# A two-layer graph kernel: last chunk's scores from centred features, supports moved into the attention, factor column on VectorE

## The edit

The last chunk's features are centred and clamped at zero without the factor 1/std, turned and multiplied for the scores, and the scores (three per node) are multiplied by 1/std afterwards; the features themselves get the factor later, for their store and the support. Three of these eight tiles are centred on ScalarE and five on VectorE. Chunk two's normalization and turning come one to three steps earlier in the last chunk of stage two, its score parts are made right behind stage two's last weight, and its score sums stand in three pieces around the last chunk's turning and scores. The 11 support tiles among the score sums and two behind them move behind attention units 0 to 6, which now hold 18. The factor column is copied by VectorE in place of GpSimd, one unit ahead. Two loads of stage two are issued in another order.

```diff
+        def drains_at(c):
+            return (3, 7, 11) if c == C1 - 1 else (3, 8, 13)
+        def elus_at(c):
+            return (6, 10, 14) if c == C1 - 1 else (6, 11, 16)
+        def ahead(c):
+            return 2 if c == C1 - 1 else 0
+        OVER_ACT, OVER_DVE = (0, 1, 4), (2, 3, 5, 6, 7)
...
-            sp.wait_ge(w_done, T // 2)
+            sp.wait_ge(w_done, T // 2 + 2)
+            factors(1)
+            sp.wait_ge(w_done, T - 4)
             rows8(0)
-            factors(1)
-            sp.wait_ge(w_done, T + 4)
+            sp.wait_ge(w_done, 2 * T - 10)
             factors(2)
...
-            def factor_column(n):
-                o, r = divmod(n, GU)
-                if n >= FB:
-                    pool.wait_ge(low_ready, n - FB + 1)
-                pool.tensor_copy(full[:, n % FB, :, F], g_all[:, o, unit_rows(n)]).then_inc(column_ready, 1)
...
             for n in range(2, NU):
                 high_part(n)
-                if n + 2 >= FB and n + 2 < NU:
-                    factor_column(n + 2)
...
+            last = h1_of[C1 - 1]
+            act.wait_ge(c_mean, 1)
+            act.wait_ge(w_done, C1 * T)
+            for k in OVER_ACT:
+                t = (C1 - 1) * Q2 + k
+                act.activation(last[:, k, :], xg[:, k, :], ACT.Relu, bias=shift[:, t:t + 1]).then_inc(over_act, 1)
             root1(C1 - 1)
-            for k in range(Q):
-                norm1(C1 - 1, k)
             keep_turned(NG - 2)
             keep_turned(NG - 1)
+            act.wait_ge(c_norm, C1)
+            act.wait_ge(x1_over, 2)
+            act.wait_ge(over_act, 2)
+            for k in range(Q):
+                t = (C1 - 1) * Q2 + k
+                act.activation(last[:, k, :], last[:, k, :], ACT.Copy, scale=rstd[:, t:t + 1]).then_inc(h1_ready, 1)
...
@@ score_parts
+                if c == C1 - 1:
+                    v.wait_ge(c_norm, C1)
...
+                else:
+                    step(v.tensor_tensor(ssum, s, rstd[:, tiles8(c)].unsqueeze(2).to_broadcast([P, Q2, H]), ALU.mult))
+                s = ssum
...
             low_of_turned(2 * (C1 - 2) + 1)
+            score_parts(C1 - 2)
             v.wait_ge(mm_done, C1 * T)
...
-            spread1(C1 - 1)
-            scale1(C1 - 1)
...
+            v.tensor_scalar(shift[:, rows], mean[:, rows], -0.5, None, ALU.mult).then_inc(c_mean, 1)
...
+            for k in OVER_DVE:
                 t = (C1 - 1) * Q2 + k
-                v.tensor_scalar(last[:, k, :], xg[:, k, :], mean[:, t:t + 1], 0.0, ALU.subtract, ALU.max).then_inc(x1_over, 1)
+                v.tensor_scalar(last[:, k, :], xg[:, k, :], shift[:, t:t + 1], 0.0, ALU.add, ALU.max).then_inc(x1_over, 1)
...
+            v.wait_ge(c_root, C1)
+            inverse(rows).then_inc(c_norm, 1)
+            score_parts(C1 - 1)
+            v.wait_ge(ht_turned, NG)
             for k in range(Q, Q2):
                 t = (C1 - 1) * Q2 + k
                 v.tensor_scalar(last[:, k, :], last[:, k, :], rstd[:, t:t + 1], None, ALU.mult).then_inc(h1_dve, 1)
-            score_parts(C1 - 2)
             low(C1 - 1, 0)
-            score_parts(C1 - 1)
             low(C1 - 1, 1)
...
+            def factor_column(n):
+                if n >= FB:
+                    v.wait_ge(low_ready, n - FB + 1)
+                step.free(v.tensor_copy(full[:, n % FB, :, F], g_all[:, n // GU, unit_rows(n)]))
             def whole_part(n):
...
+                step.settle(0)
                 v.tensor_tensor(full[:, n % FB, :, 0:F], h1f[:, unit_rows(n), :],
                                 g_all[:, o, unit_rows(n)].unsqueeze(2).to_broadcast([P, Q, F]), ALU.mult).then_inc(full_ready, 1)
+                if n + 1 < NU:
+                    factor_column(n + 1)
...
             def turn_features(q):
-                if q == NG - 1:
-                    pe.wait_ge(h1_dve, Q)
+                if q >= NG - 2:
+                    pe.wait_ge(over_act, 2 + q - (NG - 2))
+                    pe.wait_ge(x1_over, 2 if q == NG - 2 else 5)
...
-                    if c and j == 24:
+                    if c and j == (23 if c == C1 - 1 else 24):
                         turn_features(2 * (c - 1))
-                    if c and j == 29:
+                    if c and j == (27 if c == C1 - 1 else 29):
                         scores(2 * (c - 1))
                         turn_features(2 * (c - 1) + 1)
+                    if c == C1 - 1 and j == 30:
+                        scores(NG - 3)
...
-            scores(NG - 3)
             for c in range(C1 - 2):
                 score_sums(c).then_inc(part_summed, 1)
-            support(9)
+            score_sums(C1 - 2, 0, 4)
             turn_features(NG - 2)
             turn_features(NG - 1)
-            support(2)
+            score_sums(C1 - 2, 4, 6)
             scores(NG - 2)
             scores(NG - 1)
-            score_sums(C1 - 2).then_inc(part_summed, 1)
+            score_sums(C1 - 2, 6, 8).then_inc(part_summed, 1)
             score_sums(C1 - 1).then_inc(sums_done, 1)
...
-            support(3)
+            support(2)
             pe.wait_ge(d_out, 1)
...
-            support(5)
+            support(4)
...
             for n in range(NU):
                 attend(n)
-                if n < 2:
-                    support((27, 30, T)[n + 1] - (27, 30, T)[n])
+                if n < GU - 1:
+                    support((14, 18, 21, 24, 26, 28, 30, T)[n + 1] - (14, 18, 21, 24, 26, 28, 30, T)[n])
```

More of the change, by code:

```diff
@@ L237, in graph_layers @@
         c_norm, h1_ready, hi_ready, h2_ready = sem("c_norm_ready"), sem("c_h1_ready"), sem("c_hi_ready"), sem("c_h2_ready")
-        x1_over, h1_dve = sem("c_x1_over_mean"), sem("c_h1_dve")
+        x1_over, over_act, h1_dve = sem("c_x1_over_mean"), sem("c_over_act"), sem("c_h1_dve")
+        c_mean = sem("c_mean_ready")
         h1_stored, cleared, steps = sem("c_h1_stored"), sem("c_cleared"), sem("steps")
@@ L244, in graph_layers @@
         g_in, g_out, d_in, d_out = sem("e_g_in"), sem("e_g_out"), sem("e_d_in"), sem("e_d_out")
-        g_ready, column_ready = sem("e_g_ready"), sem("f_column_ready")
+        g_ready = sem("e_g_ready")
         half_in = [sem(f"f_half_in{k}") for k in range(FB)]
@@ L453, in _ @@
                 pool.dma_start(m16[:, rows, :], own[:, rows, :]).then_inc(wide_in[k], 16)
-            def factor_column(n):
-                o, r = divmod(n, GU)
-                if n >= FB:
-                    pool.wait_ge(low_ready, n - FB + 1)
-                pool.tensor_copy(full[:, n % FB, :, F], g_all[:, o, unit_rows(n)]).then_inc(column_ready, 1)
             def high_part(n):
                 o, r = divmod(n, GU)
-                pool.wait_ge(column_ready, n + 1)
                 pool.wait_ge(full_ready, n + 1)
                 pool.dma_start(xh[:, 0, o, unit_rows(n), :], full[:, n % FB, :, :]).then_inc(half_in[n % FB], 16)
[L469 to L472, removed]
             for n in range(2, NU):
                 high_part(n)
-                if n + 2 >= FB and n + 2 < NU:
-                    factor_column(n + 2)
             pool.wait_ge(t_ready, 1)
@@ L563, in norm1 @@
                         act.wait_ge(ht_turned, 2 * c)
-                    if c == C1 - 1:
-                        act.wait_ge(w_done, C1 * T)
                 act.activation(h1_of[c][:, k, :], xg[:, k, :], ACT.Relu, bias=shift[:, t:t + 1],
@@ L579, in keep_turned @@
                 act.wait_ge(ht_turned, q + 1)
-                if q == NG - 2:
-                    act.wait_ge(low_turned, q)
                 act.activation(turned_to(q), turn_bank(q), ACT.Copy).then_inc(ht_copied, 1)
@@ L605, in _ @@
                                    bias=nes[:, j:j + 1], scale=es2[:, j:j + 1]).then_inc(rel_done, 1)
-                    if c and j in (6, 11, 16):
-                        elu(c - 1, (j - 6) // 5)
-                    if c and j == 21:
+                    if c and j in elus_at(c):
+                        elu(c - 1, elus_at(c).index(j))
+                    if c and j + ahead(c) == 21:
                         root1(c - 1)
[L610 to L613, removed]
+                    if c and 24 <= j + ahead(c) < 28:
+                        norm1(c - 1, 2 * (j + ahead(c) - 24))
+                        norm1(c - 1, 2 * (j + ahead(c) - 24) + 1)
+                    if c and j + ahead(c) == 28:
                         if c == 1:
@@ L647, in high_part @@
                 act.wait_ge(full_ready, n + 1)
-                act.wait_ge(column_ready, n + 1)
                 act.activation(xh[:, 0, o, unit_rows(n), :], full[:, n % FB, :, :], ACT.Copy).then_inc(half_ready, 1)
@@ L872, in score_parts @@
                     step(v.tensor_tensor(ssum, ssum, s, ALU.add))
-                    s = ssum
+                else:
+                    step(v.tensor_tensor(ssum, s, rstd[:, tiles8(c)].unsqueeze(2).to_broadcast([P, Q2, H]), ALU.mult))
+                s = ssum
                 step(v.tensor_copy(to[:, :, 0:H], s))
@@ L905, in _ @@
                         score_parts(c - 2)
```

(62 more changed lines are left out.)

## The computation

```python
h = jnp.maximum(_layernorm(x, axis=-1), 0.0)
x = x + _L0_gnn_ref(h, adj, W, attn_src, attn_dst)     # masked attention over 4096 nodes, then elu
h = jnp.maximum(_layernorm(x, axis=-1), 0.0)
x = x + _L1_gnn_ref(h, adj, adj, gat_W, gat_a, ...)    # three heads and two GRU cells

def _gat_head(h, node_adj, edge_adj, W, a):
    hW = h @ W
    hp = (node_adj > 0).astype(hW.dtype) @ hW
    hm = (node_adj < 0).astype(hW.dtype) @ hW
    e_plus = leaky_relu(concatenate([hp, hm], axis=1) @ a, ALPHA)[:, 0]
    att = where(edge_adj > 0, e_plus[None, :], NEG_INF)
    att = softmax(att, axis=1)
    return att * edge_adj @ hW

# in _L1_gnn_ref
node_support = node_adj_norm @ h
edge_output = _gru_cell(node_support, h, edge_Wih, ...)
edge_support = (head 0 + head 1 + head 2) / 3
node_output = _gru_cell(edge_support, h, node_Wih, ...)
return de[:, None] * edge_output + dn[:, None] * node_output
```

## Where the time went without the edit

| | |
|---|---|
| time, median of 3 (range) | 381.43 us (381.21 to 381.61) |
| the profiled execution's own time | 384.6 us |
| its span on the slowest core | 382.8 us (cores 376.5 to 382.8) |
| PE busy | 365.7 us, 96% |
| DVE busy | 302.1 us, 79% |
| ACT busy | 278.4 us, 73% |
| POOL busy | 74.1 us, 19% |
| chain that ended last | PE 78%, DVE 8%, ACT 5%, DMA 4%, issue 3% |

### Profiler output for the unedited kernel

The page is one execution under the profiler, slowest core; times in us unless marked ns, Lnnn a source line. Parts: engine busy times, 40 slices in busy tenths (PEclk is TensorE's granted clock), DMA queues, the critical chain, the costliest instruction groups (busy, mean ns, idle before and its releaser), DMA issues.

```text
span 382.8 us, 8632 instructions; the slowest of 8 cores (376.5 to 382.8 us)
## 1 busy us (share of the span) xinstructions
PE 365.7 (96%) x3607; PEld 332.1 (87%) x3607; DVE 302.1 (79%) x531; ACT 278.4 (73%) x366; POOL 74.1 (19%) x98
## 2 busy tenths in 40 slices
PE   5989999999999999999999999999999995999987
PEld 3669999999999999999999999999465675797975
DVE  0786767867999777899977899976854978999944
ACT  1476766667678996778996887895451686999963
POOL 1051010002101010210002000002300484445510
PEclk9998999999999999999999999999999996999999
DMA  7989999999999999999999999421999222323200
GB/s 182 289 60 81 84 84 125 115 77 86 127 72 87 104 101 144 79 86 84 115 79 165 86 83 87 48 73 40 298 239 262 54 38 46 57 43 58 43 2 27
DMA packets 27526, 38.35 MB, mean 100 GB/s; under 512 B 4032, under 2 KB 16736, under 8 KB 27488
## 3 DMA queue, kind: packets, MB, share of 16 engines
q0 software_dynamic: 16048, 23.88, 64.5%
q1 hardware_dynamic: 11296, 13.79, 12.4%
q10 hardware_dynamic: 144, 0.13, 0.3%
HBM read 78.39 MB, written 2.38 MB: 211 GB/s over the span
## 4 chain that ended last, share of the span: by engine, by line
PE 78%; DVE 8%; ACT 5%; DMA 4%; issue 3%; SPq 1%; POOL 0%; DVEq 0%; ACTq 0%
PE banks L1205 56%; PE banks L1324 7%; PE banks L1225 4%; DMA xs<-in_x 3%; ACT mask L657 3%; PE banks L1238 2%; DVE w L901 2%; DVE mask L1013 1%; PE banks L1168 1%; PE banks L1151 1%; DMA mask<-full 1%; DVE stats L737 1%; DVE mask L999 1%; DVE oe L823 1%; PE banks L1279 1%
## 5 line engine op out<-in xcount | busy, mean ns | idle before, releaser
L1205 PE MATMUL banks<-hx,w 128*128 128x129 f32 x2048 | 231.4, 275 | 1.5 <-DVE w L901 1.5
L1205 PEld LDWEIGHTS banks<-hx,w 128*128 128x128 f32 x2048 | 229.7, 192 | 2.2 <-DVE w L901 2.1
L901 DVE SCALAR_TENSOR_TENSOR w<-rel,scal,mask 128x1024 f32<-128x1024 f32 x127 | 162.4, 1290 | 32.2 <-PE banks L1205 30.6
L604 ACT ACTIVATE rel<-rrow,scal 128x1024 f32<-128x1024 f32 x96 | 117.2, 1235 | 25.4 <-DVE w L901 25.1
L657 ACT ACTIVATE mask<-mask,late 128x512 int16<-128x512 bf16 x94 | 58.5, 711 | 6.5 <-DVE mask L1013 6.1
L1324 PEld LDWEIGHTS banks<-mask 128*128 128x128 bf16 x768 | 46.9, 101 | 11.4 <-issue 7.6
L1324 PE MATMUL banks<-mask 128*128 128x129 f16 x768 | 51.8, 227 | 4.8 <-ACT mask L657 4.6
L416 POOL DMA_DIRECT2D mask<-in_adj_b x31 | 22.1, 721 | 147.3 <-DMA mask<-in_adj_b 147.3
L604 ACT ACTIVATE rel<-banks,scal 128x1024 f32<-128x1024 f32 x31 | 37.2, 1204 | 14.7 <-DVE w L901 14.7
L1013 DVE TENSOR_TENSOR mask<-m,est 128x2048 bf16<-128x2048 bf16 x23 | 29.1, 1264 | 0.0
L461 POOL COPY full<-late 128x4 f32<-128x4 f32 x24 | 19.9, 838 | 27.5 <-DVE late L979 24.5
(11 more groups left out here) (239 smaller groups left out, 270.1 us busy)
## 6 DMA issues: line engine op xcount, KB each, us to landing
mask<-in_adj_b POOLq DMA_DIRECT2D x31, 512.0 KB, 56.4
m<-mask POOLq DMA_DIRECT2D x4, 1024.0 KB, 7.4
mask<-full POOLq DMA_DIRECT2D x22, 129.0 KB, 2.3
h<-in_x_t SPq DMA_DIRECT2D x4, 512.0 KB, 10.9
xs<-in_x SPq DMA_DIRECT2D x4, 512.0 KB, 11.7
xg<-in_x SPq DMA_DIRECT2D x4, 512.0 KB, 12.4
mask<-h_d SPq DMA_DIRECT2D x4, 512.0 KB, 7.4
rrow<-r_d SPq DMA_DIRECT2D x3, 512.0 KB, 12.2
```

The lines of the kernel that those rows point to most:

```text
L604: act.activation(rel[:, k % 2, :], rrow[:, c % 2, :] if c else wide, ACT.Relu, bias=nes[:, j:j + 1], scale=es2[:, j:j + 1]).then_inc(rel_d ...
L901: v.scalar_tensor_tensor(w[:, k % SLW, :], rel[:, k % 2, :], es[:, j:j + 1], mask[:, c, j, :], ALU.add, ALU.mult).then_inc(w_done, 1)
L1205: last = pe.matmul(acc[c % 2][it // PER][:, at:at + F1], w[:, k % SLW, it * P:(it + 1) * P], hx[:, j, 0:F1], start=j == 0 and it % PER == ...
```

## Expected

TensorE was taken to set when the attention begins, then ScalarE and VectorE to pace it. 381.4 - 4.8 (supports) - 3.7 (column copy) + 1.6 (given back) = 374.5 us; predicted 374.3 us, range 371.3 to 377.8.

## On the chip

The kernel now needs 1.3% more time.

The changed kernel takes 386.04 us (median of 6, 384.52 to 389.39) against 381.52 us (380.63 to 382.59) for the kernel before beside it: a ratio of 1.0128, 95% interval 1.0084 to 1.0171. The profiled execution took 387.1 us, with a span of 385.3 us on its slowest core (377.2 to 385.3). One execution of a later variant, in which the cores of one die ran at a lower clock, took 409.3 us and is left out of its ratio.

The account below looks back on a forecast made before the run.

Parts of the forecast that it names:

- stage two taken as unchanged but for some tenths: Stage two of the kernel: denser VectorE work in its last chunk may cost some tenths of a us.
- strongest way to slower: Attention: column copies with their waits cost VectorE 0.5 us a unit, 12 us over 24 units, giving 384.9 us; slower 0.05.
- The first term: Score sums: 11 support tiles, about 4.9 us, move behind attention units 0 to 6; attention begins about 4.8 us earlier.
- The second term: Hole in the attention: a 6.28 us GpSimd column copy delays VectorE and TensorE; on VectorE this goes, about 3.7 us.
- The part given back in the attention: First seven attention units: 18 supports, 7.9 us, against roughly 0.5 us slack each; the sum comes late, about 1.5 us.

## Review

### Why the prediction was wrong

**The main cause: two 1 KB transfers of single elements, put directly ahead of a copy that a load has to wait for.** The change issues the adjacency's diagonal (two transfers, one element a run, about 21 us to land) at step 54 of stage two in place of step 36, in a part of the change described as two loads in another order. There it stands in SyncE's queue directly ahead of the copy of the core's own rows, which then lands in 27.5 us in place of 9.2. Chunk 1's rows go into the buffer that this copy reads, so on the slowest core they arrive about 38 us after the copy was issued, VectorE waits 5.5 us for them in the middle of its weights, and TensorE stands still for 5.8 us (3.3 to 6.1 on the eight cores); its granted clock from 160 to 180 us, 1.00 before, averages 0.83 there and on five more cores. Stage two takes 242.2 us in place of 234.6. Shown by parts: with the loads' old order the whole remaining change takes 378.9 us, 0.8% less than before (ratio 0.9919); with the new order kept and only the diagonal moved behind the load that waits, 378.8 us; and the new order alone in the kernel before takes 389.3 us, 2.0% more.

This is also what the page "DMA: Bandwidth & Descriptors" of the Trainium skill lets one expect: its section "Queues, rings and completion order" says that on each DMA engine a queue's descriptors are consumed in ring order, and its section "Rules for kernel authors" that a last dimension that isn't contiguous becomes one descriptor an element. The trace agrees: 1 KB took 19 to 23 us to land on every core of every kernel here, and the copy behind it 27.5 us, without it ahead 14.2 us.

**The step that failed: stage two taken as unchanged but for some tenths.** The prediction priced the denser VectorE work of the last chunk and left out the lines that reorder and delay the loads, although they are in the diff: factors 1 and chunk 0's rows change places, and factors 2, with the diagonal behind them, go from step 36 to step 54. The denser work is 0.9 us of stage two at most with the old loads, a little over the tenths that were forecast. The load order, unpriced, cost 7.1 us (386.0 against 378.9). The prediction's strongest way to slower, 384.9 us through column copies pacing VectorE, named a nearby time for a reason that doesn't exist: on VectorE the copy takes 0.16 us and the attention got shorter. The sum gave 374.5 us and the forecast was put at 374.3, without a term for the difference.

**The first term, 4.8 us from the support tiles, had the tiles' price right; other parts of the change and the clock took some of it back.** With the loads' old order, the changed kernel takes 383.4 us when the supports stand in their old places and 378.9 us when they are moved. The stretch from stage two's last product to the last score sum falls with them from 22.4 to 17.7 us on cores whose clock held. But the kernel before needs 21.7 us there on every core, not 22.4: with its supports in place the rest of the change makes this stretch 0.7 us longer. And the prediction had no fall of the clock in this stretch. The idle time was the few tenths that it had allowed for, 0.15 and 0.3 us, in which TensorE waits for ScalarE's copy of the turned features and for VectorE's parts. Beside it and the thin score products, of three columns each, the granted clock falls to about 0.50: on one core of eight in the changed kernel, on six with the old loads. On four of these six, 64 sum products take 5.1 to 5.2 us in place of 3.64, and the stretch takes 18.9 to 19.4 us on all six. With two supports put back where the gaps were, the sums run at 3.64 us on all eight cores and the stretch takes 18.0 us.

What the centred features and the earlier turning bring by themselves isn't shown. With the supports in their old places and the old loads, everything else of the change takes 383.4 us, and the kernel before with only the column moved 380.0. No run moves the supports without the rest, so it stays open how much of the rest the move needs.

**The second term, 3.7 us from the column copy, was mis-sized.** The mechanism stood: a GpSimd copy of four elements a partition, 0.2 us at its shortest, took 6.28 us while VectorE was busy, held back the transfer behind it, and opened a hole. Moved to VectorE alone it brought 2.2 us (ratio 0.9942), 1.4 us of it in the attention of the median core. The 3.9 us hole was read from the slowest core, one of two with such a long one (4.1 on the other); the six others had 2.4 to 2.6 us. Of those about 1 us wasn't won: on these cores ScalarE waited 4.6 to 4.9 us for the masked weights that VectorE makes in the attention, and still 3.3 us with the column on VectorE, 0.8 of it near the end, where it had not waited before. The page "SBUF — State Buffer" of the Trainium skill, section "SBUF: two separate sides", says that VectorE and GpSimd share a port pair as an exclusive lock: against a GpSimd operation that reads SBUF, a VectorE operation with two SBUF inputs holds it for its whole length, and whichever comes second waits. The 6.28 us against 0.2 would fit if the copy lost the pair to several operations in a row (seven of VectorE's began meanwhile, each 0.7 to 1.2 us); no run here shows the lock itself.

**The part given back in the attention, 1.5 us for 18 supports, was too dear.** The attention takes 65.5 us with 18 supports in its first seven units and 65.5 us with five in its first two: they fit into the time in which TensorE would wait for ScalarE's weights. The feared wait for the finished sum is there, 0.8 us of ScalarE's time where it had been none, but the attention is no longer for it.

Put together with the measured sizes on the median core: 0.9 (denser stage two) - 2.6 (score sums, 21.7 to 19.1) - 1.4 (attention) = -3.1 us, against 378.9 - 381.9 = -3.0 measured with the old loads. The load order adds 7.1 by the times, about 8 by the ratios (1.0128 against 0.9919).

### What to carry to other kernels

Price every line of a diff that changes when or in which order transfers are issued, even if it moves no byte: ask what stands ahead of each transfer in its queue, and who waits for the one behind. Small strided transfers belong behind everything that someone waits for, or ahead of it by more than they take to land. And before taking filler work out of a stretch, look at what it filled: here a few tenths of idle time beside thin products cost 1.2 to 1.7 us in clock (18.9 to 19.4 us against 17.7), more than the two tiles that filled them (0.9 us).

### What the runs showed of the hardware

A queue of SyncE passes on the delay of a transfer of single elements: two transfers of 1 KB added about 13 us to the 256 KB copy behind them (27.5 against 14.2 us), 512 KB of contiguous factors about 5 at most (14.2 against 9.4; no run moves them alone). The granted clock fell to 0.50, the lower of its two levels (1.2 GHz), behind an idle time of 0.15 us and sixteen products of three columns, on six of eight cores, while the two others went through the same sequence at 1.00; two more matrix products of 512 columns ahead of those sixteen and two ahead of the last 64 sums kept it up on all eight. With no idle time ahead of the sixteen, but 0.3 us ahead of the last sums, it still fell on three of eight.
